# Linear attention's key side is moved from the projecting stage into the edge stage of a graph transformer layer

### What is the reference?

```
xn = layernorm(x)
# graph part
x_i = leaky(xn @ W1 + b1);  x_j = leaky(xn @ W2 + b2)
att = sigmoid((x_i @ wa1 + ba1)[row] + (x_j @ wa2 + ba2)[col])
gnn = segment_sum(att[:, None] * x_j[col], row) + xn
# linear attention, 8 heads of 32
q, k, v = elu(xn @ Wq.T) + 1, elu(xn @ Wk.T) + 1, xn @ Wv.T
context = k.T @ v                      (per head, over all nodes)
D_inv = 1 / max(q @ k.sum(nodes), 1e-6)
mix = (q @ context * D_inv) @ Wproj.T + bproj
x = x + gnn + mix
```

### What was edited?

The key product, its feature map, the context and key sums and the context itself leave `project`; rounds 0 to 12 of the layer 1 edge stage do them, two node tiles a round. Round 13 is written out on its own and builds the context between its edge tiles. Rounds 13 to 25 do the query side, two node tiles a round, with operations twice as wide. GpSimd's two adds a round leave `project`: VectorE adds xn there, tile by tile, and the output bias becomes a one-row matmul in the query side. `row_valid` and the normalized rows get a 26th, empty tile.

```diff
-            low, q, inv, mix = (c.enter_context(nc.sbuf_tensor(n, [128, KD * P], F32))
+            low, q, inv, mix = (c.enter_context(nc.sbuf_tensor(n, [128, 2 * D], F32))
                                 for n in ("q_low", "q_T", "mix_inv", "mix_T"))
+            xkT = c.enter_context(nc.sbuf_tensor("k_rowsT", [128, KD, 2 * P], F32))
+            xk = c.enter_context(nc.sbuf_tensor("k_rows", [P, 2, D], F32))
+            kx = c.enter_context(nc.sbuf_tensor("xk_sums", [128, KD, D], F32))
+            pM2 = c.enter_context(nc.psum_tensor("p_mix_norm", [128, 512], F32))
+            zero = k.x_all[0:1, T, :]
+            k_rows, k_mm, k_low, k_exp = sem("k_rows"), sem("k_mm"), sem("k_low"), sem("k_exp")
+            k_ready, k_sums = sem("k_ready"), sem("k_sums")
+            ctx_out, ctx_mm, ctx_ready = sem("ctx_out"), sem("ctx_mm"), sem("ctx_ready")
+            HALF = ROUNDS // 2
...
+                def attend(r, s, k_phase):
+
+                    if k_phase and s == 0:
+                        sc.wait_ge(k_sums, 1 + r)
+                        sc.activation(xkT[:, :, :], k.xnT[:, :, bass.ds(r * 2 * P, 2 * P)], ACT.Copy).then_inc(k_rows, 1)
+                        sc.activation(xk[:, :, :], k.xn_all[:, bass.ds(r * 2, 2), :], ACT.Copy).then_inc(k_rows, 1)
+                    if k_phase and s == 7:
+                        sc.wait_ge(k_low, r + 1)
+                        sc.wait_ge(k_sums, 1 + r)
+                        sc.activation(q[:, :], low[:, :], ACT.Exp).then_inc(k_exp, 1)
+                    if not k_phase and s == 5:
+                        i = r - HALF
+                        sc.wait_ge(q_mm, i + 1)
+                        sc.activation(low[:, :], pQ[:, :], ACT.Relu, scale=-1.0).then_inc(q_low, 1)
+                        sc.wait_ge(q_low, i + 1)
+                        sc.wait_ge(mix_mm, i + 1)
+                        sc.activation(q[:, :], low[:, :], ACT.Exp, scale=-1.0).then_inc(q_exp, 1)
...
+                    with sc.Fori(0, HALF) as r:
+                        rounds(r, True)
+                    with sc.Fori(HALF, ROUNDS) as r:
+                        rounds(r, False)
...
+                def k_step(r, s):
+
+                    if s == 4:
+                        v.wait_ge(k_mm, r + 1)
+                        v.tensor_scalar(low[:, :], pQ[:, :], 0.0, None, ALU.min).then_inc(k_low, 1)
+                    if s == 8:
+                        v.wait_ge(k_exp, r + 1)
+                        v.scalar_tensor_tensor(q[:, :], pQ[:, :], 0.0, q[:, :], ALU.max, ALU.add).then_inc(k_ready, 1)
+
+                def context_step(s):
+
+                    if s == 2:
+                        v.wait_ge(k_sums, 1 + HALF + 1)
+                        v.tensor_copy(kx[:, :, :], pM[:, :].rearrange("p (i c) -> p i c", i=KD)).then_inc(ctx_out, 1)
+                        for h in range(HEADS):
+                            i, at = h * HD // 128, h * HD % 128
+                            v.tensor_copy(k.ctx[at:at + HD, i, 1, at:at + HD], pM2[at:at + HD, i:i + 1].broadcast_to([HD, HD]))\
+                                .then_inc(ctx_ready, 1)
+                    if s == 5:
+                        v.wait_ge(ctx_mm, 1)
+                        for h in range(HEADS):
+                            i, at = h * HD // 128, h * HD % 128
+                            v.tensor_copy(k.ctx[at:at + HD, i, 0, at:at + HD],
+                                          pY[at:at + HD, i * D + h * HD:i * D + (h + 1) * HD]).then_inc(ctx_ready, 1)
+
                 def mix_step(r, s):
 
+                    i = r - HALF
                     if s == 7:
-
-                        v.wait_ge(q_exp, r + 1)
-                        v.scalar_tensor_tensor(q[:, :], pQ[:, 0:KD * P], 0.0, q[:, :], ALU.max, ALU.add)\
-                            .then_inc(q_ready, 1)
+                        v.wait_ge(q_exp, i + 1)
+                        v.scalar_tensor_tensor(q[:, :], pQ[:, :], 0.0, q[:, :], ALU.max, ALU.add).then_inc(q_ready, 1)
                     if s == 10:
-                        v.wait_ge(mix_mm, 1 + r + 1)
-                        v.tensor_scalar(inv[:, :], pM[:, KD * P:2 * KD * P], 1e-6, None, ALU.max).then_inc(inv_ready, 1)
-                    if s == 11:
-                        v.wait_ge(inv_ready, r * 2 + 1)
-                        v.reciprocal(inv[:, :], inv[:, :]).then_inc(inv_ready, 1)
-                    if s == 12:
-                        v.wait_ge(inv_ready, r * 2 + 2)
-                        v.tensor_tensor(mix[:, :], pM[:, 0:KD * P], inv[:, :], ALU.mult).then_inc(mix_ready, 1)
+                        v.wait_ge(mix_mm, 1 + i + 1)
+                        v.tensor_scalar(inv[:, :], pM2[:, :], 1e-6, None, ALU.max).then_inc(inv_ready, 1)
+                    if s in (11, 12):
+                        part_of = slice((s - 11) * D, (s - 10) * D)
+                        v.wait_ge(inv_ready, i * 3 + 1)
+                        v.reciprocal(inv[:, part_of], inv[:, part_of]).then_inc(inv_ready, 1)
+                    if s == 13:
+                        v.wait_ge(inv_ready, i * 3 + 3)
+                        v.wait_ge(y_mm, i + 1)
+                        v.tensor_tensor(mix[:, :], pM[:, :], inv[:, :], ALU.mult).then_inc(mix_ready, 1)
                     if s == 15:
-                        dst = sums[:, bass.ds(r, 1), :]
-                        v.wait_ge(y_mm, r + 1)
+                        dst = sums[:, bass.ds(i * 2, 2), :]
+                        v.wait_ge(y_mm, 1 + i + 1)
                         v.wait_ge(added, 1 + r * EB + s)
-                        v.tensor_tensor(dst, dst, pY[0:P, 0:D].unsqueeze(1), ALU.add).then_inc(y_added, 1)
-                        v.wait_ge(y_added, 1 + r + 1)
-
-                def tiles_of_round(r, more, begin=False):
+                        v.tensor_tensor(dst, dst, pY[0:P, :].rearrange("p (u c) -> p u c", u=2), ALU.add).then_inc(y_added, 1)
+                        v.wait_ge(y_added, 1 + i + 1)
...
+                    with v.Fori(0, HALF) as r:
+                        tiles_of_round(r, True, k_phase=True)
+                first = HALF if layer else 0
+                tiles_of_round(first, True, begin=True)
+                with v.Fori(first + 1, ROUNDS - 1) as r:
...
+                def k_edge(start):
+
+                    nc.tensor.matmul(pM[:, :].rearrange("p (i c) -> p i c", i=KD), k.ones[0:1, :],
+                                     zero.unsqueeze(1).broadcast_to([1, KD, D]), start=start, stop=not start)
+                    return nc.tensor.matmul(pM2[:, 0:KD], k.ones[0:1, :], zero[:, 0:KD], start=start, stop=not start)
+
+                def k_step(r, s):
+
+                    if s == 2:
+                        pe.wait_ge(k_rows, 2 * r + 2)
+                        pe.wait_ge(k_ready, 1 + r)
+                        for u in range(2):
+                            for i in range(KD):
+                                last = nc.tensor.matmul(pQ[:, u * D:(u + 1) * D], xkT[:, i, u * P:(u + 1) * P],
+                                                        w["m1_WkvT"][:, i, 0:D], start=i == 0, stop=i == KD - 1)
+                        last.then_inc(k_mm, 1)
+                    if s == 12:
+                        pe.wait_ge(k_ready, 1 + r + 1)
+                        for u in range(2):
+                            for i in range(KD):
+                                nc.tensor.matmul(pM[:, i * D:(i + 1) * D], xk[:, u, i * 128:(i + 1) * 128],
+                                                 q[:, u * D:(u + 1) * D], start=False, stop=False)
+                            for i in range(KD):
+                                at = u * D + i * 128
+                                last = nc.tensor.matmul(pM2[:, i:i + 1], q[:, at:at + 128], k.valid[:, bass.ds(r * 2 + u, 1)],
+                                                        start=False, stop=False)
+                        last.then_inc(k_sums, 1)
+
+                def context_step(s):
+
+                    if s == 0:
+                        k_edge(False).then_inc(k_sums, 1)
+                    if s == 4:
+                        pe.wait_ge(ctx_out, 1)
+                        for i in range(KD):
+                            for j in range(KD):
+                                last = nc.tensor.matmul(pY[:, i * D:(i + 1) * D], kx[:, j, i * 128:(i + 1) * 128],
+                                                        w["m1_WkvT"][:, j, D:2 * D], start=j == 0, stop=j == KD - 1)
+                        last.then_inc(ctx_mm, 1)
+                    if s == 8:
+                        pe.wait_ge(ctx_ready, 2 * HEADS)
+
                 def mix1_step(r, s):
 
+                    m = r - HALF
                     if s == 0:
-                        pe.wait_ge(q_ready, 1 + r)
+                        pe.wait_ge(q_ready, 1 + m)
                         for o in range(KD):
                             for i in range(KD):
-                                last = nc.tensor.matmul(pQ[:, o * P:(o + 1) * P],
```

(156 more changed lines are left out.)

20 lines of the change are left out of this document (8 added, 12 removed).

### Where does the old version spend its time?

How to read it: one execution, slowest core, us unless ns; L and a number is a source line. 1 busy time by engine, 2 the same in 40 slices (tenths; PEclk the granted TensorE clock), 3 DMA queues, 4 the chain that set the end, 5 groups by cost and what they waited for, 6 DMA issues and landing times. The chain is left out here.

```text
span 2440.6 us, 41581 instructions
## 1 busy us (share of the span) xinstructions
PE 1891.2 (77%) x10138; PEld 1494.0 (61%) x10138; DVE 1647.2 (67%) x3661; ACT 1063.7 (44%) x2308; POOL 1433.9 (59%) x1227
## 2 busy tenths in 40 slices
PE   1899977777777798599908876666666655999998
PEld 0577643343434488599907754444444455999998
DVE  8999865555555423488766766666666657887886
ACT  5688700000000033265533345555555532666665
POOL 0466467777777500255451157777777603999997
PEclk9999978877787698599959988988988857999999
DMA  4000133333333400467510023333333534777776
GB/s 151 1 1 1 50 102 105 105 104 105 105 105 104 79 0 28 158 216 245 192 54 23 22 75 107 108 108 108 107 109 109 100 118 149 238 240 234 236 237 172
DMA packets 106550, 281.43 MB, mean 115 GB/s; under 512 B 24436, under 2 KB 61048, under 8 KB 93336
## 3 DMA queue, kind: packets, MB, share of 16 engines
q0 software_dynamic: 58832, 135.84, 21.2%
q1 hardware_dynamic: 36656, 133.37, 15.7%
q10 hardware_dynamic: 11032, 11.90, 1.4%
HBM read 250.04 MB, written 30.98 MB: 115 GB/s over the span
## 5 line engine op out<-in xcount | busy, mean ns | idle before, releaser
L881 PE MATMUL p_part<-edge_rows,one_hot 128*128 128x256 f32 x1664 | 611.1, 483 | 300.4 <-DVE one_hot L731 131.8
L881 PEld LDWEIGHTS p_part<-edge_rows,one_hot 128*128 128x128 f32 x1664 | 318.8, 224 | 555.5 <-DVE one_hot L731 221.5
L652 POOL DMA_INDIRECT edge_rows<-xn_d,gather_idx x416 | 393.4, 946 | 151.0 <-issue 122.4
L652 POOL DMA_INDIRECT edge_rows<-xj_d,gather_idx x416 | 394.3, 948 | 136.6 <-issue 115.1
L780 DVE TENSOR_TENSOR node_sums<-node_sums,p_part 128x256 f32 x416 | 175.0, 421 | 201.3 <-PE p_part L881 199.2
L660 ACT ACTIVATE gather_idx<-sorted_edges 128x4 int32 (+1 forms) x214 | 42.7, 201 | 509.0 <-PE p_part L881 480.6
L1361 POOL TENSOR_TENSOR w_lo_e<-w_raw_early,w_hi_e 128x2048 fp32r<-128x2048 f32 x46 | 213.1, 4632 | 79.4 <-DVE w_lo_e L1415 78.7
L672 ACT ACTIVATE att<-a_rows,edge_rows 128x128 f32 x416 | 161.1, 399 | 210.7 <-DMA edge_rows<-xj_d,gather_idx 209.5
L731 DVE SCALAR_TENSOR_TENSOR one_hot<-iota_row,sorted_edges,att 128x128 f32<-128x128 f32 x416 | 144.5, 348 | 148.4 <-ACT att L672 137.5
L1367 POOL DMA_INDIRECT rows_e<-xn_d,slot_node x100 | 129.2, 1292 | 177.7 <-issue 171.8
L1337 ACT ACTIVATE p_H_e<-p_H_e,bias_e 128x256 f32<-128x256 f32 x384 | 155.9, 444 | 155.7 <-PE p_H_e L1453 155.7
(11 more groups left out here) (360 smaller groups left out, 4170.9 us busy)
## 6 DMA issues: line engine op xcount, KB each, us to landing
w_raw_early<-in_f_w SPq DMA_DIRECT2D x78, 1024.0 KB, 5.2
w_raw_e<-in_f_w SPq DMA_DIRECT2D x24, 1024.0 KB, 4.8
edge_rows<-xn_d,gather_idx POOLq DMA_INDIRECT x416, 2.7
edge_rows<-xj_d,gather_idx POOLq DMA_INDIRECT x416, 2.8
bias_e<-in_f_b SPq DMA_DIRECT2D x50, 132.0 KB, 2.3
xn_d<-x_normed SPq DMA_DIRECT2D x10, 640.0 KB, 3.2
y_d<-out_rows_e ACTq DMA_DIRECT2D x16, 256.0 KB, 3.1
out<-x_res SPq DMA_DIRECT2D x1, 3328.0 KB, 11.4
```

What stands on the lines that cost most here:

```text
L652: g.indirect_dma_start(out=rows[:, s, :], out_offset=None, in_=table, in_offset=bass.IndirectOffsetOnAxis(ap=idx[:, s // QT, s % QT:s % QT ...
L881: nc.tensor.matmul(part[s % 4][0:P, 0:D], hot[:, s, :], rows[:, s, 0:D], start=True, stop=True).then_inc(summed, 1)
```

### How long did it take before?

| what | value |
|---|---|
| runs | 2446.36, 2438.32, 2445.91 us; median 2445.91 |
| profiled execution | 2442.55 us, its span 2440.6 us |
| projecting stage, 1350 to 1400 us: busy of 50 us | TensorE 43.55, VectorE 34.51, ScalarE 16.27, GpSimd 11.72; granted clock 1.00 |
| layer 1 edge stage, 1600 to 1700 us: busy of 100 us | TensorE 69.25, VectorE 66.62, ScalarE 55.19, GpSimd 75.75; granted clock 0.88 |
| gathers of layer 1, 416 on GpSimd | 394.3 us busy, mean 948 ns; 136.6 us idle before them, 115.1 of it issue |
| part of the span that the chain of work that ended last gives to TensorE | 15%, all of it in layer 1's experts |

### Did it help?

Run time went up by 2.3%.

The changed kernel took 2499.51 us (median of four runs, 2497.16 to 2499.87) against 2443.95 us before (2438.32 to 2446.36): a ratio of 1.0229, 95% interval 1.0208 to 1.0249. The forecast was 2413 us. The profiled executions, with spans of 2495.2 and 2440.6 us, split as follows (project: from its first memset to the first gather; edge stage: from there to the first store of the routing after it).

What follows compares the result with a forecast made beforehand. The prediction took TensorE to pace projecting (afterwards a 3.5 us loop per tile) and GpSimd's gathers to bound the edge stage. Its terms, 33 + 4 - 4 = 33 us less, gave 2413 us, range 2399 to 2431 us.

Steps and rivals of the forecast that it cites:

- The projecting stage saves 37 us with its tail: Projecting stage: about 33 us less over its rounds, plus about 4 us less between last output store and first gather.
- 21 was forecast: Projecting stage: a round of five tiles takes 21 us instead of 27.6, about 33 us less in all.
- not 3.5: Projecting stage: the loop norm, transpose, product, bias, maximum takes about 3.5 us a tile and is the new bound.
- the 4 us forecast: End of projecting: gathers begin at 1427.1 after the last store at 1417.9, held by the context tail; about 4 us goes.
- GpSimd's two long additions held VectorE: Projecting stage: under GpSimd's two long adds a round, now removed, a VectorE operation takes 2.19 us instead of 0.41.
- GpSimd runs several tiles ahead: Edge stage: GpSimd's lead hides the added work, per first-half round some 5 us TensorE, 3 us VectorE and ScalarE.
- 4 us for the changeover and the end: Edge stage: 4 us added for the changeover between its halves and a longer end.
- 20.4 us of gathers a round: Edge stage: GpSimd's 16 gathers a round set the pace, 20.4 us a round with their idle time.
- The strongest way to the other side: Edge stage, second half: wider bursts put TensorE and VectorE behind the gathers, 3 us for 13 rounds, near 2452 us.
- 0.85 for faster and 0.04 for slower: Whole kernel: chance 0.85 of faster by over 0.5%, 0.11 of within 0.5%, 0.04 of slower.

### Why was the prediction wrong?

**The cause.** In rounds 13 to 25 of the edge stage the query side of two node tiles is one chain through TensorE, ScalarE, VectorE and TensorE again, and the chain of the next round starts behind its end. A round is 27.5 us long by this chain, where it took 20.2 us before, when the 16 gathers of a round set the pace. With the query side at one tile a round, which leaves out half of its work, and all else as changed, the kernel took 2403.9 us instead of 2499.5: 95.6 us of the 102.5 us that the edge stage lost. The stage itself then took 536.5 us, 5.3 more than before the change.

**What makes the chain so long.** With one tile a round the chain was short enough to hide behind the gathers (20.2 us a round before, 19.9 us in that run). The second tile adds a second reciprocal of 1.74 us on VectorE and about twice the columns in every step; the output bias, moved here by the change, adds two bias rows as products. Edge-tile steps that the engines take in between stand in the chain too, some 5.4 us of a round. And TensorE runs out of work while VectorE makes the reciprocals: two idle stretches of 1.5 and 2.1 us with one edge product of 0.70 us between them. Behind these the projection, its bias rows, the last edge product (the last product of a one-hot matrix with gathered rows) and the next query product run at 634 instead of 380 ns a matmul, the lower of the two levels, 1.2 GHz. With products of constants put into the two stretches the granted clock from 1700 to 1900 us was 0.99 instead of 0.78, a round took 22.8 us and the kernel 2441.0 us: 58.6 us of the loss came back with the rate. The Trainium skill, "TensorE: Matmul & The Clock Gate", section "What's actually happening", says that a clock gate throttles TensorE by default, to half of its clock, and that activity releases it; the trace agrees, with these numbers. The other edits gave back about what they took out of the chain, or more where the rate recovered with it: without the bias rows the kernel took 2454.8 us, without the second reciprocal 2468.1 us, with the last edge product moved out of the chain 2486.5 us. With the products of constants and without the second reciprocal it took 2433.2 us, a round 22.2 us, but there the added products themselves held up the projection.

Point by point:

- *The projecting stage saves 37 us with its tail.* Right in kind and too small: 150.4 us became 104.6, 45.8 less. A round fell from 27.6 to 19.4 us where 21 was forecast, since the tiles follow each other every 3.2 us (the products for x_i of three tiles in a row start at 1321.36, 1324.52 and 1327.68) and not 3.5; the tail, from the last store to the first gather, fell from 9.2 to 5.0 us, the 4 us forecast. That GpSimd's two long additions held VectorE also proved right: the operation that took 2.19 us beside one of them now takes 0.42 us in each of its 25 runs. What that alone saved was not measured. The Trainium skill, "SBUF — State Buffer", section "SBUF: two separate sides", says that an operation of VectorE with two inputs in SBUF and a GpSimd operation that reads SBUF exclude each other for their whole length, and the trace agrees: the stretched operation ended at 1362.79 us, just behind the addition, which ended at 1362.51.
- *GpSimd runs several tiles ahead and hides what is added to the edge stage; 4 us for the changeover and the end.* This is the step that failed. For the key half it held: GpSimd was busy 75.6 of 100 us there as before, and with the query side at one tile a round the whole stage was 5.3 us longer than before, near the 4 us allowed. For the query half it did not: a round grew by 7.3 us, and the edge stage lost 102.5 us in all and not 4. GpSimd's waits for its next indices among the gathers rose from 11.3 to 102.4 us. The forecast's 20.4 us of gathers a round was slightly high, as its idle time has in it 10.1 us ahead of the first gather; nothing hangs on that. Running ahead absorbs a delay that comes once, or work that the other engines have room for; it does not absorb a chain that is longer than the gathers of a round and comes every round. The busy shares (TensorE 69, VectorE 67 of 100 us before) said that there was room, and there was: VectorE is less busy in the second half than before, 55 of 100 us. They could not show that the steps wait for one another.
- *The strongest way to the other side that the prediction named: the bursts and their waits make TensorE and VectorE fall behind by 3 us a round, 2452 us.* The mechanism was near, the size was not: 7.3 us a round. The forecast priced neither the reciprocals nor the bias rows nor a fall of the clock, though the trace of the kernel before has a reciprocal of 1.75 us in each of its 26 rounds, and matmuls of the query side at the half rate too, up to 635 ns in the projection. There, and in the run with one tile a round, they did no harm, as the gathers took longer than the chain.
- *Chances.* 0.85 for faster and 0.04 for slower fit a saving that did come, and an edge stage with slack in every engine; but slack in every engine does not bound a chain.

What stays open: what the second reciprocal costs at the full rate; how the 2.6 us by which a round at the full rate is still longer than before divide over the chain's steps; and the 4.9 us by which the stages ahead, whose code is the same, ended sooner in the profiled execution.

### What carries over to other kernels?

When work moves under a stage that something else bounds, lay out its steps as a chain over the engines, add their durations and those of the other steps that the engines take between them, and compare the sum with the period that shall hide it; room on each engine is not enough. Doubling the work in half of the rounds keeps the total and doubles the chain: spreading it (one tile a round fitted behind the gathers, with 20.2 us a round before the change and 19.9 us in the run with half of the query work) or overlapping one round's end with the next one's start are other things than packing it. The overlap was not tried here. And look at what TensorE does just ahead of a burst, for a stretch of idling there can be paid with the burst's rate.

### What did the runs show of the hardware?

- Seven added products of constants a round made the kernel 58.6 us faster: TensorE's granted clock from 1700 to 1900 us was 0.99 with them and 0.78 without.
- A product with one row of weights is no cheaper for having one row: two passes of 256 columns took 1.22 us at the half rate and, with the constants added, 0.69 us at the full one, beside 2.08 and 1.13 us for four passes with 128 rows.
- A reciprocal of 128x256 on VectorE took 1.74 us, four times as long as an addition or a maximum of that size (0.42 us in the kernel before).
- An operation of VectorE that reads two SBUF operands took 2.19 us while GpSimd added two SBUF tiles, and 0.42 us without it.
